# Laying two neighbouring columns of a pair side by side in the stack of products

## The chip, the cores and the metric

The kernel runs on one core of a Trainium2 chip. The metric is the device time of one execution in microseconds (us), as the median of several runs. The engines are called as in the profile: PE (TensorE, matrix products; PEld is its weight load), DVE (VectorE), ACT (ScalarE), POOL (GpSimd, which also issues the gathers) and SP (SyncE, which issues the plain loads).

## What is computed

A recommendation tower over 512 rows. For each row 32 embeddings of 64 numbers are gathered from 32 tables; every pair (i, j) of the 496 pairs of embeddings gives one number by a bilinear form with its own 64 x 64 kernel; these 496 numbers and 16 dense ones go through three dense layers.

```
e = stack([tbl_f[ids[:, f]] for f in range(32)], axis=1)          # 512 x 32 x 64
z = einsum('bne,hne,bnh->bn', e[:, ROW], kernel, e[:, COL])       # 512 x 496
h = relu(concat([z, dense_ctx]) @ W_top1 + b_top1)                # 512 x 512
h = relu(h @ W_top2 + b_top2)                                     # 512 x 256
y = h @ W_top3                                                    # 512 x 1
```

All data are float32.

## The kernel before

The 512 rows are four tiles of 128 rows, one row per partition. The 496 pairs are cut into 32 pieces. A piece belongs to two neighbouring embeddings (the halves of the piece) and takes 7 or 8 partners of each, so it holds 14 or 16 pairs of 64 products. For a piece PE multiplies the transposed embeddings of the two owners (tile `qt`) with the kernel columns of the piece and leaves 2 x 512 (or 2 x 448) numbers per row in the bank set `ps_t`, of which there are three (`SLOTS`); the function is `bilinear`, line 482. DVE multiplies them by the partners' embeddings, elementwise (`multiply`). What is left is to sum the 64 products of each pair, and that is shared out in two ways.

Twenty pieces of a tile are written into a ring of eight buffers (line 430) and summed along the row: by DVE itself (line 439), by POOL in halvings (line 290) with a last sum on DVE (line 445), and by ACT, one column at a time (line 362). The table `REDUCER` names DVE (V) or POOL (G) for each piece, `SHARE` how many columns ACT takes. These sums land in `z`, and PE transposes `z` (`turn_rows`, lines 508 to 510).

The other twelve pieces (a dot in `REDUCER`) are stacked: DVE writes their products into the tile `stack` (line 424), and PE sums them while it transposes, in `stack_sums` (line 500): for each e of the 64 it takes the columns of all pairs at this e as weights and adds the transposed block into one bank, for each half of the partitions separately. `stack_a` holds eight pieces, 128 columns, and is done in four steps of 16 values of e; `stack_b` holds four pieces, 64 columns, in two steps of 32. With two halves a tile has 256 such transposes, and the four tiles 1024, each with its own weight load. In the layout before, the tile is `[P, EMB, 16 * 12]`: the columns of all pairs at one e lie together, 192 words, and the products of one pair lie 192 words (768 bytes) apart.

The order is written out by hand. Every engine walks the pieces of a tile in the order `ORDER[t]`; between two pieces PE carries out the `side_steps`: turning embeddings (`turn`, line 467), the steps of `stack_a` in the second half of a tile, those of `stack_b` at the start of the next one, and in the next tile `turn_rows` and the steps of the tower (lines 520, 529, 535). ACT reads the results of these steps in the same order, between its shares: `qt` (line 312), the stacks (lines 316 to 324), the rows (lines 328 and 329). POOL gathers the embeddings of tile t + 1 (line 272) between its halvings of tile t, one gather between two steps of a halving. DVE does the last sum of a POOL piece four pieces later (`G_LAG`). In the last tile the stacked pieces come first (`STACK_FIRST`), both stacks are summed inside the tile, and the rows and the tower end the kernel.

A product waits for PE's piece, for its ring buffer (or, in the stack, for PE to have read the last tile's products) and for its embeddings. A step of a stack waits for the products of all its pieces.

Of the kernel before, what the change touches and what calls it, by code (L numbers as in the profile page):

```python
# [11 lines left out]
P = 128  # L12
FIELDS = 32
EMB = 64
# [42 lines left out]
def owner(piece):  # L57
    return 2 * (piece % 16)


def first_partner(piece):
    return 1 if piece < 16 else 9


def partners(piece):
    return 8 if piece < 24 else 7
# [10 lines left out]
def dlrm_tower(nc, dense, ids, tables, k_in, w1, b1, w2, b2, w3, ident_in, y_out):  # L77
# [14 lines left out]
    stack_slot = {piece: n for n, piece in enumerate(STACK_A + STACK_B)}  # L92
# [71 lines left out]
    with ExitStack() as ctx:  # L164
        def sb(name, shape, dt=FP32):
            return ctx.enter_context(nc.sbuf_tensor(name, shape, dt))
# [7 lines left out]
        k_sb = sb("k_sb", [P, KC])  # L174
        emb = sb("emb", [P, 2, FIELDS + WRAP, EMB])
        qt = sb("qt", [P, 2, FIELDS // 2 * P])
        stack = sb("stack", [P, EMB, 16 * len(stack_slot)])
        ring = sb("ring", [P, RING, 2 * BANK])
        w1_sb = sb("w1_sb", [P, A1, D1])
        w2_sb = sb("w2_sb", [P, A2, D2])  # L180
# [4 lines left out]
        ident = sb("ident", [P, P])  # L185
# [34 lines left out]
        def wait_emb(eng, t, g):  # L220
            eng.wait_ge(emb_here[t % 2][g], 16 * GROUP * (t // 2 + 1))
# [10 lines left out]
        @block.sync  # L232
        def _(sp):
            def load_kernel(c):
                lo = kcol[NEAR_FIRST[CHUNK * c]]
                hi = kcol[NEAR_FIRST[CHUNK * (c + 1)]] if c + 1 < NCHUNK else KC
                sp.dma_start(k_sb[:, lo:hi], k_in[:, lo:hi]).then_inc(k_here[c], 16)

            def wrap(t):

                for g in range(-(-WRAP // GROUP)):
                    wait_emb(sp, t, g)
                if t >= 2:
                    sp.wait_ge(mult_done, (t - 1) * NP)
                sp.dma_start(emb[:, t % 2, FIELDS:, :], emb[:, t % 2, 0:WRAP, :]).then_inc(wrap_here[t % 2], 16)

            sp.dma_start(ids_sb[:], ids).then_inc(ids_here, 16)
            sp.dma_start(ident[:], ident_in).then_inc(ident_here, 16)
            for c in range(NCHUNK):
                load_kernel(c)  # L250
            sp.dma_start(dense_sb[:], dense).then_inc(dense_here, 16)
            wrap(0)
            sp.dma_start(w1_sb[:], w1).then_inc(weights_here, 16)
            sp.dma_start(w2_sb[:], w2).then_inc(weights_here, 16)
            sp.dma_start(w3_sb[:], w3).then_inc(weights_here, 16)
            sp.dma_start(b1_sb[:], b1).then_inc(weights_here, 16)
            sp.dma_start(b2_sb[:], b2).then_inc(weights_here, 16)
            for t in range(1, TILES):
                wrap(t)
            sp.wait_ge(q_free, len(q_users))  # L260
            sp.dma_start(y_out, y_sb[:]).then_inc(y_stored, 16)
            sp.wait_ge(y_stored, 16)
# [123 lines left out]
        @block.vector  # L386
        def _(dve):
            seen = [-1]

            def wait_partners(t, k):  # L390

                piece = ORDER[t][k]
                top = owner(piece) + 1 + first_partner(piece) + partners(piece) - 1
                for g in range(seen[0] + 1, min(top, FIELDS - 1) // GROUP + 1):
                    wait_emb(dve, t, g)
                    seen[0] = g
                if top >= FIELDS:
                    dve.wait_ge(wrap_here[t % 2], 16 * (t // 2 + 1))

            def multiply(t, k):  # L400
                n = t * NP + k
                if k == 0:
                    seen[0] = -1
                    if t >= 2:
                        dve.wait_ge(z_full, z_place["rows", t - 2, 0] + 1)
                piece = ORDER[t][k]
                w = partners(piece) * EMB
                if stacked(t, k):
                    if t >= 1:
                        user = ("stack_a", t - 1, STACK_A_STEPS - 1) if piece in STACK_A else ("stack_b", t - 1, STACK_B_STEPS - 1)  # L410
                        dve.wait_ge(z_full, z_place[user] + 1)
                        dve.wait_ge(q_full, q_place[user] + 1)
                elif row_number[t, k] >= RING:
                    s, h = rows[row_number[t, k] - RING]
                    dve.wait_ge(vsum_done if REDUCER[s][h] == "V" else gfinal_done, reduced(REDUCER[s][h], s, h))
                    dve.wait_ge(asum_done, shared(s, h))
                wait_partners(t, k)
                dve.wait_ge(pairs_done, n + 1)
                windows = emb[:, t % 2, owner(piece) + first_partner(piece), :]
                bilinear = ps_t[:, n % SLOTS, :].rearrange("p (o c) -> p o c", o=2)[:, :, 0:w]  # L420
                if stacked(t, k):

                    col = 16 * stack_slot[piece]
                    dve.tensor_tensor(  # L424
                        stack[:, :, col:col + 16].rearrange("p e (o n) -> p o n e", o=2),
                        bilinear.rearrange("p o (n e) -> p o n e", e=EMB),
                        bass.AP(windows.tensor, windows.offset, [windows.ap[0], [EMB, 2], [EMB, w // EMB], [1, EMB]]),
                        ALU.mult).then_inc(mult_done, 1)
                else:
                    dve.tensor_tensor(  # L430
                        prod_of(t, k)[:, 0:2 * w].rearrange("p (o c) -> p o c", o=2), bilinear,
                        bass.AP(windows.tensor, windows.offset, [windows.ap[0], [EMB, 2], [1, w]]),
                        ALU.mult).then_inc(mult_done, 1)

            def sum_piece(t, k):
                dve.wait_ge(mult_done, t * NP + k + 1)
                src = prod_of(t, k)[:, 0:rest(t, k) * EMB].rearrange("p (n e) -> p n e", e=EMB)
                col = zcol[ORDER[t][k]]
                dve.tensor_reduce(z[:, t % 2, col:col + rest(t, k)], src, AX_X, ALU.add).then_inc(vsum_done, 1)  # L439

            def finish_halved(t, k):
                dve.wait_ge(gsum_step, HALVINGS * reduced("G", t, k))
                src = prod_of(t, k)[:, 0:rest(t, k) * EMB].rearrange("p (n e) -> p n e", e=EMB)
                col = zcol[ORDER[t][k]]
                dve.tensor_reduce(z[:, t % 2, col:col + rest(t, k)], src[:, :, 0:PART], AX_X, ALU.add).then_inc(gfinal_done, 1)

            for t in range(TILES):
                for k in range(NP):
                    multiply(t, k)
                    for lag, kind, do in ((1, "V", sum_piece), (G_LAG, "G", finish_halved)):  # L450
                        s, h = divmod(t * NP + k - lag, NP)
                        if s >= 0 and REDUCER[s][h] == kind:
                            do(s, h)
            for lag, kind, do in ((G_LAG, "G", finish_halved), (1, "V", sum_piece)):
                for h in range(NP - lag, NP):
                    if REDUCER[LAST][h] == kind:
                        do(LAST, h)

        @block.tensor
        def _(pe):  # L460
# [25 lines left out]
            def stack_sums(t, which, part):  # L486

                pieces, parts = (STACK_A, STACK_A_STEPS) if which == "stack_a" else (STACK_B, STACK_B_STEPS)
                if part == 0:
                    first = z_place[which, t, parts - 1]  # L490
                    if first:
                        pe.wait_ge(z_free, first)
                    pe.wait_ge(q_free, q_place[which, t, parts - 1])
                    pe.wait_ge(mult_done, t * NP + max(place[t][piece] for piece in pieces) + 1)
                lo = 16 * stack_slot[pieces[0]]
                m = 16 * len(pieces)
                for e in range(part * EMB // parts, (part + 1) * EMB // parts):
                    for half, bank in enumerate((ps_z, ps_q)):
                        on = slice(64 * half, 64 * half + 64)
                        last = pe.matmul(bank[0:m, 0:64], stack[on, e, lo:lo + m], ident[on, on], is_transpose=True,  # L500
                                         start=(e == 0), stop=(e == EMB - 1))
                        if e == EMB - 1:
                            last.then_inc(q_full if half else z_full, 1)
# [38 lines left out]
            for s in range(BLOCK // 2):  # L542
                two = emb[:, 0, 2 * s:2 * s + 2, :].rearrange("p f e -> p (f e)")
                last = pe.transpose(ps_q[:, s * P:(s + 1) * P], two, ident[:])  # L544
# [71 lines left out]
```

## Time and profile before

| what | value |
|---|---|
| time, three runs | 286.92, 287.62, 288.24 us; median 287.62 us |
| profiled execution | 289.45 us, its span 287.5 us |
| mean granted clock of TensorE | 0.917 of full speed |
| PE busy | 210.4 us, 73% of the span |
| DVE busy | 204.8 us, 71% |
| ACT busy | 170.6 us, 59% |
| POOL busy | 170.5 us, 59% |
| DVE, stacked products (line 424) | 92.3 us in 48 instructions |
| DVE, products into the ring (line 430) | 91.9 us in 80 instructions |
| PE, the stacks' transposes (line 500) | 37.3 us and 37.4 us in 512 instructions each |

The span runs from the first instruction to the last; the execution's time has a little more around it. Busy times of different engines overlap, and one engine's instructions can overlap among themselves by a little, so that shares are no sum of a path. In a timeline the bracket behind an instruction gives the time for which its engine was idle before it, and what ended that.

### The profile page before, as it was taken

The page shows a single profiled execution, that of the slowest core. Times are in us where ns is not written, and L with a number is a line of the kernel's source. Part 1 is how long each engine was busy: PE and PEld are TensorE (multiplying, and loading weights), DVE is VectorE, ACT ScalarE, POOL GpSimd, SP SyncE. Part 2 cuts the span into 40 slices and gives each one's busy share as a digit, 9 for nine tenths or more (in the row PEclk, how much of TensorE's full clock was granted, in tenths as well). Part 3 has the DMA queues.
Part 4 walks back from the last instruction along what each step waited for, and adds up shares of the span by engine and source line. Part 5 has one row for each costly group of instructions (what it writes and reads, how often), then busy time and mean ns, then how long its engine had stood idle before and what let it go on. Part 6 is the DMA issues. An engine that isn't in the chain of part 4 may idle for free.

```text
span 287.5 us, 5778 instructions
## 1 busy us (share of the span) xinstructions
PE 210.4 (73%) x1820; PEld 119.1 (41%) x1820; DVE 204.8 (71%) x208; ACT 170.6 (59%) x1279; POOL 170.5 (59%) x231
## 2 busy tenths in 40 slices
PE   0045786569769899969798999630796997969284
PEld 0021321146345455633554556310363652647073
DVE  0007699929976989997699899970369499974900
ACT  1003556568974676997737779970333164798912
POOL 5777777789988687898867789887020102440000
PEclk9999599979988999997799999995598899997959
DMA  6997811112011010121110112111000000000000
GB/s 223 393 387 272 284 25 29 30 24 89 19 22 23 16 23 19 23 86 21 26 18 19 21 18 86 24 22 23 5 2 0 0 1 0 6 0 3 0 0 0
DMA packets 8159, 16.39 MB, mean 57 GB/s; under 512 B 3009, under 2 KB 3265, under 8 KB 8002
## 3 DMA queue, kind: packets, MB, share of 16 engines
q1 hardware_dynamic: 4034, 11.84, 11.1%
q0 software_dynamic: 4096, 4.20, 7.5%
q8 instruction: 14, 0.23, 0.3%
q14 instruction: 15, 0.12, 0.1%
HBM read 14.06 MB, written 0.00 MB: 49 GB/s over the span
## 4 chain that ended last, share of the span: by engine, by line
PE 44%; DVE 18%; POOL 14%; ACT 12%; issue 8%; DMA 3%; DVEq 1%
PE ps_t L482 24%; POOL emb L272 11%; ACT ring L362 10%; DVE stack L424 8%; DVE ring L430 7%; PE ps_q L520 7%; PE ps_z L500 4%; POOL ring L290 3%; PE ps_q L500 3%; DVE z L439 3%; PE ps_q L529 3%; DMA emb<-tbl,ids_sb 3%; PE ps_q L467 2%; DMA ids_sb<-ids 1%; ACT h_t L336 0%
## 5 line engine op out<-in xcount | busy, mean ns | idle before, releaser
L362 ACT ACTIVATE ring<-ring 128x64 f32<-128x64 f32 x603 | 144.8, 243 | 57.2 <-DVE ring L430 57.1
L482 PE MATMUL ps_t<-k_sb,qt 64*128 64x512 f32 (+1 forms) x512 | 139.6, 654 | 16.0 <-DVE stack L424 6.5
L272 POOL DMA_INDIRECT emb<-tbl,ids_sb x128 | 121.9, 952 | 31.0 <-issue 27.8
L430 DVE TENSOR_TENSOR ring<-ps_t,emb 128x1024 f32<-128x1024 f32 (+1 forms) x80 | 91.9, 1164 | 38.5 <-DMA emb<-tbl,ids_sb 23.3
L362 ACT ACTIVATION_READ_ACCUMULATOR ring<-ring 128x1 f32 x603 | 113.7, 189 | 0.0
L424 DVE TENSOR_TENSOR stack<-ps_t,emb 128x1024 f32<-128x1024 f32 x48 | 92.3, 1933 | 29.4 <-PE ps_t L482 29.3
L290 POOL TENSOR_TENSOR ring<-ring 128x256 f32<-128x256 f32 (+5 forms) x99 | 48.4, 492 | 55.4 <-DVE ring L430 53.1
L482 PEld LDWEIGHTS ps_t<-k_sb,qt 64*128 64x128 f32 x512 | 48.4, 204 | 68.7 <-issue 58.2
L500 PEld LDWEIGHTS ps_z<-ident,stack 64*128 64x128 f32 (+1 forms) x512 | 36.2, 131 | 25.5 <-issue 18.0
L500 PE MATMUL ps_z<-ident,stack 64*128 64x64 f32 (+1 forms) x512 | 37.3, 230 | 11.7 <-DVE stack L424 5.1
L500 PE MATMUL ps_q<-ident,stack 64*128 64x64 f32 (+1 forms) x512 | 37.4, 231 | 0.0
L500 PEld LDWEIGHTS ps_q<-ident,stack 64*128 64x128 f32 (+1 forms) x512 | 36.2, 131 | 0.0
L439 DVE TENSOR_REDUCE z<-ring 128x8 f32<-128x512 f32 (+2 forms) x47 | 30.4, 649 | 0.0
L312 ACT ACTIVATE qt<-ps_q 128x512 f32<-128x512 f32 x16 | 9.3, 581 | 27.1 <-PE ps_q L544 16.4
L467 PE MATMUL ps_q<-ident,emb 128*128 128x128 f32 x60 | 10.5, 301 | 19.5 <-DMA emb<-tbl,ids_sb 13.0
L520 PE MATMUL ps_q<-zt,w_sb 128*128 128x128 f32 x128 | 19.7, 320 | 3.4 <-issue 3.4
L520 PEld LDWEIGHTS ps_q<-zt,w_sb 128*128 128x128 f32 x128 | 18.3, 230 | 8.4 <-issue 8.4
L467 PEld LDWEIGHTS ps_q<-ident,emb 128*128 128x128 f32 x60 | 6.7, 148 | 31.1 <-issue 31.1
L544 PE MATMUL ps_q<-ident,emb 128*128 128x128 f32 x4 | 1.1, 428 | 17.3 <-DMA emb<-tbl,ids_sb 17.3
L336 ACT ACTIVATE h_t<-ps_q,b_sb 128x128 f32<-128x128 f32 x16 | 4.6, 367 | 14.8 <-PE ps_q L520 14.8
L529 PE MATMUL ps_q<-h_t,w_sb 128*128 128x128 f32 x64 | 8.2, 281 | 1.3 <-ACT h_t L336 1.3
L529 PEld LDWEIGHTS ps_q<-h_t,w_sb 128*128 128x128 f32 x64 | 7.4, 191 | 3.8 <-ACT h_t L336 2.2
(24 smaller groups left out, 28.3 us busy)
## 6 DMA issues: line engine op xcount, KB each, us to landing
k_sb<-k_in SPq DMA_DIRECT2D x10, 512.0 KB, 8.0
emb<-tbl,ids_sb POOLq DMA_INDIRECT x128, 2.5
k_sb<-k_in SPq DMA_DIRECT2D x4, 480.0 KB, 16.2
emb<-emb SPq DMA_DIRECT2D x4, 480.0 KB, 3.3
w_sb<-w SPq DMA_DIRECT2D x1, 1024.0 KB
k_sb<-k_in SPq DMA_DIRECT2D x2, 448.0 KB, 14.2
w_sb<-w SPq DMA_DIRECT2D x1, 512.0 KB
ids_sb<-ids SPq DMA_DIRECT2D x1, 64.0 KB, 1.8
```

What stands on the lines that cost most here:

```text
L272: pool.indirect_dma_start(emb[:, t % 2, f, :], None, tables[f], bass.IndirectOffsetOnAxis(ap=ids_sb[:, t, f:f + 1], axis=0),).then_inc(emb ...
L290: pool.tensor_tensor(v[:, :, 0:w], v[:, :, 0:w], v[:, :, w:2 * w], ALU.add).then_inc(gsum_step, 1)
L312: act.activation(qt[:, t % 2, g * BANK:(g + 1) * BANK], ps_q[:], ACT.Copy).then_inc(q_free, 1)
L362: last = act.activation(src, src, ACT.Copy, accum_out=z[:, t % 2, col:col + 1])
L424: dve.tensor_tensor(stack[:, :, col:col + 16].rearrange("p e (o n) -> p o n e", o=2), bilinear.rearrange("p o (n e) -> p o n e", e=EMB), b ...
L430: dve.tensor_tensor(prod_of(t, k)[:, 0:2 * w].rearrange("p (o c) -> p o c", o=2), bilinear, bass.AP(windows.tensor, windows.offset, [windo ...
L439: dve.tensor_reduce(z[:, t % 2, col:col + rest(t, k)], src, AX_X, ALU.add).then_inc(vsum_done, 1)
L467: last = pe.transpose(ps_q[:, s * P:(s + 1) * P], two, ident[:])
L482: last = pe.matmul(ps_t[:, n % SLOTS, half * BANK:half * BANK + w], qt[on, t % 2, s * P:(s + 1) * P], k_sb[on, kcol[piece]:kcol[piece] + w ...
L500: last = pe.matmul(bank[0:m, 0:64], stack[on, e, lo:lo + m], ident[on, on], is_transpose=True, start=(e == 0), stop=(e == EMB - 1))
L520: last = pe.matmul(ps_q[:, m * P:(m + 1) * P], w1_sb[:, a, m * P:(m + 1) * P], zt[:, a, :], start=(a == 0), stop=(a == A1 - 1))
L529: last = pe.matmul(ps_q[:, m * P:(m + 1) * P], w2_sb[:, a, m * P:(m + 1) * P], h1_t[:, a * P:(a + 1) * P], start=(a == 0), stop=(a == A2 - 1))
```

## The change

The tile `stack` gets the shape `[P, 32, 192, 2]` for `[P, 64, 192]`: the products of a pair at e = 2i and 2i + 1 lie side by side, and the pairs of words of all 192 columns follow each other. DVE's stacked product writes two words together, then goes on 1536 bytes further; its inputs are read in the same order as before, written with one dimension more. A transpose of the stacks reads its 128 or 64 weight columns at every second word, 8 bytes apart, where they were adjacent. The order of the work, the waits and all other instructions are as they were, and the tile has the same size.

```
-        stack = sb("stack", [P, EMB, 16 * len(stack_slot)])
+        stack = sb("stack", [P, EMB // 2, 16 * len(stack_slot), 2])
...
                     dve.tensor_tensor(
-                        stack[:, :, col:col + 16].rearrange("p e (o n) -> p o n e", o=2),
-                        bilinear.rearrange("p o (n e) -> p o n e", e=EMB),
-                        bass.AP(windows.tensor, windows.offset, [windows.ap[0], [EMB, 2], [EMB, w // EMB], [1, EMB]]),
+                        stack[:, :, col:col + 16, :].rearrange("p e (o n) r -> p o n e r", o=2),
+                        bilinear.rearrange("p o (n e r) -> p o n e r", r=2, e=EMB // 2),
+                        bass.AP(windows.tensor, windows.offset, [windows.ap[0], [EMB, 2], [EMB, w // EMB], [2, EMB // 2], [1, 2]]),
                         ALU.mult).then_inc(mult_done, 1)
...
-                        last = pe.matmul(bank[0:m, 0:64], stack[on, e, lo:lo + m], ident[on, on], is_transpose=True,
+                        last = pe.matmul(bank[0:m, 0:64], stack[on, e // 2, lo:lo + m, e % 2], ident[on, on], is_transpose=True,
                                          start=(e == 0), stop=(e == EMB - 1))
```

## Rows read from the trace of the kernel before

**Rows 1.** Waits of POOL, 95 to 120 and 150 to 200 us: total, times, longest

```profile
POOL ring L290 <- DVE ring L430: 3.9, 4, 1.9
...
POOL ring L290 <- DVE ring L430: 4.6, 4, 2.6
```

**Rows 2.** Timeline of PE: start us, us, instruction, idle before and releaser

```profile
83.28 0.21 PE L500 MATMUL ps_z<-ident,stack 64*64 64x64 f32 x1 [2.10 <-DVE stack L424]
...
97.23 1.13 PE L482 MATMUL ps_t<-k_sb,qt 64*128 64x512 f32 x4 [0.83 <-DVE stack L424]
...
125.96 0.65 PE L482 MATMUL ps_t<-k_sb,qt 64*128 64x448 f32 x2 [0.43 <-DVE ring L430]
...
128.82 0.30 PE L467 MATMUL ps_q<-ident,emb 128*128 128x128 f32 x1 [1.84 <-ACT zt L318]
...
139.49 0.28 PE L500 MATMUL ps_z<-ident,stack 64*64 64x64 f32 x1 [1.78 <-DVE stack L424]
...
202.53 0.45 PE L467 MATMUL ps_q<-ident,emb 128*128 128x128 f32 x1 [12.97 <-DMA emb<-tbl,ids_sb]
...
207.80 0.22 PE L500 MATMUL ps_z<-ident,stack 64*64 64x64 f32 x1 [0.47 <-DVE stack L424]
...
221.09 0.49 PE L520 MATMUL ps_q<-zt,w_sb 128*128 128x128 f32 x1 [2.62 <-issue]
...
245.63 0.24 PE L500 MATMUL ps_z<-ident,stack 64*128 64x64 f32 x1 [0.70 <-DVE stack L424]
...
257.37 0.21 PE L500 MATMUL ps_z<-ident,stack 64*64 64x64 f32 x1 [2.35 <-ACT zt L316]
```

**Rows 3.** Timeline of DVE, end of tile 0 and start of tile 1

```profile
81.12 0.21 DVE L445 TENSOR_REDUCE z<-ring 128x7 f32<-128x56 f32 x1 [0.21 <-POOL ring L290]
...
93.91 1.21 DVE L430 TENSOR_TENSOR ring<-ps_t,emb 128x1024 f32<-128x1024 f32 x1
```

**Rows 4.** Groups by line and shape: busy us, mean ns of one, idle before

```profile
L424 DVE TENSOR_TENSOR stack<-ps_t,emb 128x1024 f32<-128x1024 f32 x48 | 92.3, 1933 | 29.4 <-PE ps_t L482 29.3
L430 DVE TENSOR_TENSOR ring<-ps_t,emb 128x1024 f32<-128x1024 f32 x48 | 58.0, 1219 | 31.0 <-DMA emb<-tbl,ids_sb 23.3 <-PE ps_t L482 7.5
...
L430 DVE TENSOR_TENSOR ring<-ps_t,emb 128x896 f32<-128x896 f32 x32 | 34.1, 1081 | 7.6 <-PE ps_t L482 7.6
```

**Rows 5.** Timeline of DVE in tile 3

```profile
213.53 3.67 DVE L424 TENSOR_TENSOR stack<-ps_t,emb 128x1024 f32<-128x1024 f32 x2 [0.71 <-PE ps_t L482]
...
235.33 1.94 DVE L424 TENSOR_TENSOR stack<-ps_t,emb 128x1024 f32<-128x1024 f32 x1 [0.36 <-PE ps_t L482]
...
238.94 3.66 DVE L424 TENSOR_TENSOR stack<-ps_t,emb 128x1024 f32<-128x1024 f32 x2
242.46 1.20 DVE L430 TENSOR_TENSOR ring<-ps_t,emb 128x1024 f32<-128x1024 f32 x1
243.58 1.91 DVE L424 TENSOR_TENSOR stack<-ps_t,emb 128x1024 f32<-128x1024 f32 x1
...
246.04 3.48 DVE L430 TENSOR_TENSOR ring<-ps_t,emb 128x1024 f32<-128x1024 f32 x3
```

**Rows 6.** Timeline of PE inside stack_b of tile 0 and stack_a of tile 1

```profile
88.63 0.22 PE L500 MATMUL ps_z<-ident,stack 64*64 64x64 f32 x1
...
88.96 0.22 PE L500 MATMUL ps_z<-ident,stack 64*64 64x64 f32 x1
...
115.08 0.22 PE L500 MATMUL ps_q<-ident,stack 64*128 64x64 f32 x1
...
115.58 0.22 PE L500 MATMUL ps_q<-ident,stack 64*128 64x64 f32 x1
```

**Rows 7.** Timeline of POOL, the first of four waits in tiles 1 and 2

```profile
95.20 0.72 POOL L290 TENSOR_TENSOR ring<-ring 128x256 f32<-128x256 f32 x1 [1.86 <-DVE ring L430]
...
151.22 0.72 POOL L290 TENSOR_TENSOR ring<-ring 128x256 f32<-128x256 f32 x1 [2.56 <-DVE ring L430]
```

**Rows 8.** Timeline of ACT, a start of its shares in tile 3

```profile
218.28 0.26 ACT L362 ACTIVATE ring<-ring 128x64 f32<-128x64 f32 x1 [5.47 <-DVE ring L430]
```

## The prediction

> **What bounds the kernel now.** I read the busy shares first: PE 73%, DVE 71%, ACT and POOL 59% of the span. No engine fills it, so the question is which wait ends last in each stretch. The waits of POOL come next. Before 90 us it never waits for DVE; between 95 and 120 us (tile 1) it waits 3.9 us for DVE's products, between 150 and 200 us (tile 2) 4.6 us, in four pieces each [rows 1], and otherwise goes from one gather or halving to the next. The last gather of tile 3 lands just before the PE transposes that waited 12.97 us for it [rows 2]. So up to 202.5 us the end is set by POOL, and a faster DVE can pull tile 3's start forward by 3.9 + 4.6 = 8.5 us and not more, whatever it saves in busy time. The reader sees the same coupling from the other side at the end of tile 0, where DVE has to wait 0.21 us for POOL's halving [rows 3]: it is already as far ahead as POOL lets it be.
>
> After 202.5 us POOL has time to spare, and the timeline of PE shows the chain: it waits for DVE's stacked products at 207.80, for something behind them at 221.09, for the last stacked product at 245.63, and for ACT at 257.37 [rows 2]. From about 247 us ACT sums its shares without a gap, and the tail behind it holds no stacked product.
>
> **The change part by part.** Counts of instructions, semaphores and DMAs stay. What changes is where 48 products are written and how 1024 weight loads read them.
>
> *The writing.* A stacked product of 1024 elements takes 1933 ns, one of the same 1024 elements into the ring 1219 ns, one of 896 elements 1081 ns [rows 4]. The last two give 1.08 ns per element and 115 ns fixed; the stacked one then pays (1933 - 115)/1024 = 1.77 ns per element. The operands have the same shapes and order; the difference is that each element goes 768 bytes beyond the one before. In the new layout two elements go side by side. Ends: 1.93 us, if nothing changes, and 1.22 us, since a destination in pairs has no reason to beat a contiguous one. I take the low end: a place now costs 1.77 ns, and a pair needs 2 x 1.08 = 2.16 ns to be computed, so one place per pair fits under the arithmetic. If it added up instead (half the surcharge), the product would take 1.58 us. The pace counts rather than the duration, since neighbours overlap a little: two stacked products in a row take (242.46 - 238.94)/2 = 1.76 us each, three ring products (3.48 - 1.22)/2 = 1.13 us from start to start [rows 5]. I count 0.63 us for each of the 48, 30 us of DVE time in all.
>
> The Trainium skill (Vector Engine (DVE) Microarchitecture Reference, Measured stream behaviour on trn2) says that a port keeps its full rate when its elements come in runs of at least two adjacent 4-byte words from an 8-byte boundary, and gives 1.71 ns per column for a destination that hops at every element. The trace's 1.77 agrees with the latter, and by the rule the low end is right.
>
> *The reading.* Each weight load now takes 128 (first stack) or 64 (second stack) columns at every second word. The trace shows them contiguous only: eight pairs of transposes from 115.08 to 115.58, 62.5 ns a pair with 128 columns, and six from 88.63 to 88.96, 55 ns with 64 [rows 6]. Half the columns shorten the pace by 12% only, so mostly something other than the columns sets it. Ends: no extra time (nothing less is read, so no gain), or 1.77 ns a column, what DVE pays for a place. I take no extra time, by the nearest row, the same columns from the same partitions; no work hides a surcharge, and both higher prices are rivals below.
>
> Here two pages of the Trainium skill disagree. The rule above, if it held for TensorE's port as well, speaks against the change, because a weight word's next neighbour is no longer adjacent. SBUF — State Buffer, Specifications (TRN2), asks for two hits in a 16-byte line for full bandwidth, which a step of 8 bytes still has; by that the load costs nothing. No row here shows either.
>
> **The sum**, against the profiled execution (289.45 us; span 287.5 and 1.95 around it).
>
> 1. *Tile 0.* Between 33 and 57 us DVE gets ahead by six products x 0.63 = 3.8 us, and POOL takes it back by the wait at 81.12 [rows 3]. What stays is the tile's last stacked product, on which PE's second stack waits 2.10 us at 83.28 [rows 2]: tile 1 starts 0.63 us earlier.
> 2. *Tile 1.* POOL's first wait, 1.86 us at 95.20 [rows 7], is for the ring product at 93.91 [rows 3], behind the third piece's stacked product: 0.63 + 0.63 = 1.26 us go, 0.60 stay. PE loses its wait of 0.83 us for a stacked product at 97.23 [rows 2] and is then without a gap until POOL's other three waits (3.9 - 1.86 = 2.0 us). Each of those products depends on PE, which is 0.63 + 0.83 = 1.46 us earlier, and on DVE, which no longer falls behind PE; POOL, at first only 1.26 us earlier, finds them done. POOL gains 1.26 + 2.0 = 3.3 us. ACT's shares of the tile's second half, which start on the product that ends the last of these waits, move with it, and so does PE's wait for ACT at 128.82 [rows 2].
> 3. *Tile 2.* It starts 3.3 us earlier, and two stacked products close before it (PE waits 1.78 us for the last at 139.49, [rows 2]) bring about 1.1 more: 4.4; with the third piece's product 5.0. POOL, 3.3 earlier, had waited 2.56 us there [rows 7]; 5.0 - 3.3 = 1.7 of it go. The other three waits, 4.6 - 2.56 = 2.0 us, go as in tile 1. POOL is now 3.3 + 1.7 + 2.0 = 7.0 us earlier, and so are the transposes of 202.53.
> 4. *Tile 3.* 0.47 us at 207.80 goes [rows 2]. The two stacked products at 213.53 [rows 5] stand before the ring product whose shares on ACT start at 218.28 [rows 8], and behind these ACT evacuates what PE waits for at 221.09 [rows 2]: 2 x 0.63 = 1.26 us. PE then sets the pace until 235. From 235.33 DVE does, with four stacked products (235.33, two at 238.94, 243.58) [rows 5] before the first stack at 245.63 [rows 2]: 4 x 0.63 = 2.52 us, and ACT's unbroken run starts that much earlier. Together 4.25 us.
>
> 7.0 + 4.25 = 11.2 us: 278.2 us for the profiled execution. The median of the runs, 287.62, lies 1.83 below that execution, so **276.4 us** against the median, 3.9% faster. Of 30 us saved on DVE some 19 end up hidden behind POOL, PE and ACT.
>
> **The rivals.**
> - *The weight load doubles* (125 ns a pair with 128 columns, about 62 with 64): 64 pairs x 62.5 ns = 4.0 us a tile in the first stack, 64 x 7 ns = 0.45 in the second. Before ACT's release at 128.82 PE has 1.84 - (3.3 - 1.46) = 0 us to spare, and the 0.43 us that it waits for DVE at 125.96 [rows 2]: tile 2 starts 3.5 us later than in step 3, so POOL loses 1.5 there in place of 5.0, and 2.0 as before, 3.5 for 7.0. In tile 3 the wait of 2.35 us at 257.37 [rows 2] covers part: 4.0 - 2.35 + 0.45 = 2.1 of the 4.25 go. 3.5 + 2.15 = 5.6: 282.0 us. For it: 62.5 against 55 ns says that 128 columns already reach the pace. Against: no row shows a load that its reading holds up.
> - *The weight load pays 1.77 ns for every column*, the slower side: 227 ns a pair, 10.5 us a tile in the first stack, and 113 ns, 3.7 us, in the second. Tile 1 starts about 7 us later (14.2 less the 3.8 won in tile 0 and the products after it), tile 2 another 11, and the end another 11 (10.5 - 2.35 + 2 x 3.7 - 4.25): 29 us, so 317 us. It decides from about 6 us a tile, some 1.05 ns per column, where the gain is used up. For it: DVE's port shows this price for single words. Against: the load takes 128 columns in at most 62.5 ns now, 0.49 ns each, so its port is not DVE's.
>
>   This is the case of the Trainium skill's rule on adjacent words (Vector Engine (DVE) Microarchitecture Reference, Measured stream behaviour on trn2), carried over to another port.
> - *Half the surcharge stays* (1.58 us a product): half of every term, 282.0 us. For it: the price is per place. Against: the 2.16 ns that a pair needs anyway.
> - *The change doesn't do what it says*: the pair pattern has one dimension more, and a product stays at 1.93 us; 287.6 us.
> - *More*: POOL loses all its 8.5 us: 8.5 + 4.25 = 12.75, 274.9 us.
>
> **How the numbers follow.** My forecast 0.58 (274 to 279 by itself); doubled load 0.15; half the surcharge 0.06; more 0.04; no effect 0.07; the load at 1.77 ns 0.10. A measurement of this kernel can tell about 0.5%, 1.4 us, from no change. Faster: 0.58 + 0.15 + 0.06 + 0.04 = 0.83; same 0.07; slower 0.10. The range from 272 to 285 leaves out the last two cases, 0.17; its low end lies below the 274.9 because each of some ten terms is read to a few tenths of a us.
>
> **What would show it.** Right: stacked products of 1.2 us; pairs of transposes still 62 and 55 ns apart; POOL's waits for DVE before tile 3 about 1.5 us in place of 8.5; tile 3's transposes near 195.5 us; its first stack near 234 us. Wrong: products above 1.5 us, or a pair of transposes above 100 ns. A tile 3 that starts at 195 and ends as late as before would mean that ACT, not DVE, sets its last third.

## The result, and the profile after

278.51 us (median of four runs, 276.55 to 279.38) against 287.27 (286.13 to 288.24) for the kernel before on the same chip: ratio 0.969, 95% interval 0.962 to 0.975, so 3.1% faster. The forecast was 276.4 us with a range of 272 to 285. The profiled execution after took 279.38 us, its span 276.3.

The head of the page after (busy us, share of the span, instructions; then the granted clock of TensorE in 40 slices):

```profile
span 276.3 us, 5778 instructions
PE 216.0 (78%) x1820; PEld 130.9 (47%) x1820; DVE 175.8 (64%) x208; ACT 170.6 (62%) x1279; POOL 170.4 (62%) x231
PEclk9999699979997999999999999997579999999969
```

DVE loses 29 busy us (204.8 before) for 11.2 us of span; weight loads (PEld, 119.1 us before) gain 11.8. The groups by shape, beside [rows 4]:

```profile
L424 DVE TENSOR_TENSOR stack<-ps_t,emb 128x1024 f32<-128x1024 f32 x48 | 58.2, 1219 | 38.9 <-PE ps_t L482 38.9
L430 DVE TENSOR_TENSOR ring<-ps_t,emb 128x1024 f32<-128x1024 f32 x48 | 58.0, 1216 | 36.3 <-DMA emb<-tbl,ids_sb 23.9 <-PE ps_t L482 12.1
...
L500 PEld LDWEIGHTS ps_z<-ident,stack 64*128 64x128 f32 x256 | 32.9, 213 | 11.2 <-issue 6.6 <-ACT qt L312 4.6
...
L500 PEld LDWEIGHTS ps_z<-ident,stack 64*64 64x64 f32 x256 | 18.1, 146 | 8.5 <-issue 8.5
```

A stacked product now takes as long as one into the ring: the whole surcharge is gone. A weight load of 128 columns takes 213 ns; with adjacent columns it is 144, one of 64 columns 146 against 123 (first experiment, same shapes). Next POOL's waits for DVE from 90 to 200 us, in total and one by one, beside [rows 1, 7]:

```profile
POOL ring L290 <- DVE ring L430: 2.4, 5, 0.8
```

```profile
94.27 0.74 POOL L290 TENSOR_TENSOR ring<-ring 128x256 f32<-128x256 f32 x1 [0.80 <-DVE ring L430]
...
107.19 0.73 POOL L290 TENSOR_TENSOR ring<-ring 128x256 f32<-128x256 f32 x1 [0.60 <-DVE ring L430]
...
113.60 0.74 POOL L290 TENSOR_TENSOR ring<-ring 128x256 f32<-128x256 f32 x1 [0.27 <-DVE ring L430]
...
159.46 0.73 POOL L290 TENSOR_TENSOR ring<-ring 128x256 f32<-128x256 f32 x1 [0.50 <-DVE ring L430]
```

8.5 us have become 2.4 (the fifth piece is 0.26 us at 165.87). Why these remain is seen on DVE, whose ring product at 105.90 is the one awaited at 107.19:

```profile
76.42 0.21 DVE L445 TENSOR_REDUCE z<-ring 128x7 f32<-128x56 f32 x1 [1.35 <-POOL ring L290]
...
81.24 0.21 DVE L445 TENSOR_REDUCE z<-ring 128x7 f32<-128x56 f32 x1 [0.95 <-POOL ring L290]
...
104.16 1.23 DVE L424 TENSOR_TENSOR stack<-ps_t,emb 128x1024 f32<-128x1024 f32 x1 [1.54 <-PE ps_t L482]
...
105.90 1.21 DVE L430 TENSOR_TENSOR ring<-ps_t,emb 128x1024 f32<-128x1024 f32 x1
```

At the end of tile 0 DVE waits 1.35 and 0.95 us for POOL, so it is as far ahead as POOL allows. Up to 104.16 it stands still for 1.54 us until PE delivers: POOL waits for DVE by name, but DVE is only passing on PE's time. PE's timeline, beside [rows 2, 6]:

```profile
56.41 0.32 PE L500 MATMUL ps_z<-ident,stack 64*128 64x64 f32 x1
...
56.88 0.33 PE L500 MATMUL ps_z<-ident,stack 64*128 64x64 f32 x1
...
82.73 0.24 PE L500 MATMUL ps_z<-ident,stack 64*64 64x64 f32 x1 [2.16 <-DVE stack L424]
...
88.59 0.22 PE L500 MATMUL ps_z<-ident,stack 64*64 64x64 f32 x1
...
89.08 0.22 PE L500 MATMUL ps_z<-ident,stack 64*64 64x64 f32 x1
...
113.73 0.28 PE L500 MATMUL ps_z<-ident,stack 64*128 64x64 f32 x1
...
114.57 0.28 PE L500 MATMUL ps_z<-ident,stack 64*128 64x64 f32 x1
...
127.62 0.66 PE L467 MATMUL ps_q<-ident,emb 128*128 128x128 f32 x4
...
136.00 0.24 PE L500 MATMUL ps_z<-ident,stack 64*64 64x64 f32 x1 [1.12 <-DVE stack L424]
...
196.77 1.09 PE L467 MATMUL ps_q<-ident,emb 128*128 128x128 f32 x4 [12.12 <-DMA emb<-tbl,ids_sb]
...
214.50 2.02 PE L520 MATMUL ps_q<-zt,w_sb 128*128 128x128 f32 x16 [2.32 <-issue]
...
234.86 0.30 PE L500 MATMUL ps_z<-ident,stack 64*128 64x64 f32 x1
...
247.52 0.22 PE L500 MATMUL ps_z<-ident,stack 64*64 64x64 f32 x1
```

Seven pairs of transposes with 128 columns take 0.84 us, 120 ns a pair (62.5 before); eight with 64 columns take 0.49, 61 ns (55 before). The wait for ACT before the turn (1.84 us before) is gone at 127.62: PE now works through it. Tile 3's transposes start at 196.77, 5.76 us earlier; from there to the end it takes 79.5 us, before 85.0.

The chain of work that ended last, by engine in shares of the span, before and then after:

```profile
PE 44%; DVE 18%; POOL 14%; ACT 12%; issue 8%; DMA 3%; DVEq 1%
```

```profile
POOL 42%; PE 39%; issue 11%; DVE 4%; DMA 2%; ACT 1%; DVEq 0%; POOLq 0%
```

Before, the chain runs from 22 to about 172 us through PE, DVE and ACT, and through POOL's gathers from there to tile 3. After, DVE has nearly left it: POOL holds it up to 81 us, from 114 to 146 and from 166 to tile 3, and PE in the two stretches between.

### The profile page after: what moved, and what is told of

Same layout as the page of the kernel before. It is cut to its first block, busy times and chain, and to the rows that moved or that the text cites. A ratio compares the mean times of both kernels' runs of the same rounds, so it can differ in the third digit from the quotient of the medians.

```text
span 276.3 us, 5778 instructions
## 1 busy us (share of the span) xinstructions
PE 216.0 (78%) x1820; PEld 130.9 (47%) x1820; DVE 175.8 (64%) x208; ACT 170.6 (62%) x1279; POOL 170.4 (62%) x231
## 4 chain that ended last, share of the span: by engine, by line
POOL 42%; PE 39%; issue 11%; DVE 4%; DMA 2%; ACT 1%; DVEq 0%; POOLq 0%
POOL emb L272 33%; PE ps_t L482 20%; POOL ring L290 9%; PE ps_q L520 6%; PE ps_z L500 5%; PE ps_q L529 3%; PE ps_q L500 3%; DVE ring L430 2%; PE ps_q L467 1%; DVE z L439 1%; DMA emb<-tbl,ids_sb 1%; DVE stack L424 1%; DMA ids_sb<-ids 1%; ACT h_t L336 0%; PE ps_q L535 0%
## 5 line engine op out<-in xcount | busy, mean ns | idle before, releaser
L482 PE MATMUL ps_t<-k_sb,qt 64*128 64x512 f32 (+1 forms) x512 | 133.8, 638 | 9.7 <-ACT qt L312 5.1
L424 DVE TENSOR_TENSOR stack<-ps_t,emb 128x1024 f32<-128x1024 f32 x48 | 58.2, 1219 | 38.9 <-PE ps_t L482 38.9
L290 POOL TENSOR_TENSOR ring<-ring 128x256 f32<-128x256 f32 (+5 forms) x99 | 48.3, 492 | 48.1 <-DVE ring L430 45.6
L500 PEld LDWEIGHTS ps_z<-ident,stack 64*128 64x128 f32 (+1 forms) x512 | 51.0, 179 | 19.7 <-issue 15.1
L500 PE MATMUL ps_z<-ident,stack 64*128 64x64 f32 (+1 forms) x512 | 51.0, 256 | 7.6 <-ACT qt L312 4.4
L500 PE MATMUL ps_q<-ident,stack 64*128 64x64 f32 (+1 forms) x512 | 51.1, 256 | 0.0
L500 PEld LDWEIGHTS ps_q<-ident,stack 64*128 64x128 f32 (+1 forms) x512 | 51.0, 179 | 0.0
L520 PEld LDWEIGHTS ps_q<-zt,w_sb 128*128 128x128 f32 x128 | 16.8, 213 | 8.3 <-issue 8.3
L520 PE MATMUL ps_q<-zt,w_sb 128*128 128x128 f32 x128 | 18.0, 301 | 3.3 <-issue 3.3
L445 DVE TENSOR_REDUCE z<-ring 128x8 f32<-128x64 f32 (+1 forms) x33 | 6.8, 207 | 4.7 <-POOL ring L290 4.7
```

The lines of the kernel that those rows point to most:

```text
L290: pool.tensor_tensor(v[:, :, 0:w], v[:, :, 0:w], v[:, :, w:2 * w], ALU.add).then_inc(gsum_step, 1)
L424: dve.tensor_tensor(stack[:, :, col:col + 16, :].rearrange("p e (o n) r -> p o n e r", o=2), bilinear.rearrange("p o (n e r) -> p o n e r" ...
L482: last = pe.matmul(ps_t[:, n % SLOTS, half * BANK:half * BANK + w], qt[on, t % 2, s * P:(s + 1) * P], k_sb[on, kcol[piece]:kcol[piece] + w ...
L500: last = pe.matmul(bank[0:m, 0:64], stack[on, e // 2, lo:lo + m, e % 2], ident[on, on], is_transpose=True, start=(e == 0), stop=(e == EMB ...
L520: last = pe.matmul(ps_q[:, m * P:(m + 1) * P], w1_sb[:, a, m * P:(m + 1) * P], zt[:, a, :], start=(a == 0), stop=(a == A1 - 1))
```

## The experiments

The first four shared one chip and 11 runs of the kernel before (median 286.15 us), the last four another (286.9).

**1. The writing alone.** The products stay in pairs, and the weights are read adjacent.

```
-  ... stack[on, e // 2, lo:lo + m, e % 2] ...
+  ... stack[on, e // 2, :, :].rearrange("p c r -> p (c r)")[:, 2 * lo + e % 2 * m:2 * lo + e % 2 * m + m] ...
```

> The changed kernel, except that each transpose of the stacks reads adjacent words again (the same words of the tile, each once, but a pass takes both words of half the columns instead of one word of all; the sums of the stacked pairs are therefore not the reference's). Both theories: products into the stack stay at 1.22 us, pairs of transposes go back to about 62 ns (128 columns) and 55 ns (64). Theory 1, the slower load (120 ns a pair) made PE the bound of the second halves of tiles 1 and 2 and so held back part of the gain: tile 3's transposes come 1 to 2 us before 196.8, the whole is 1.5 to 3 us below the changed kernel, about 276 us, which is what was forecast for a free reading. Theory 2, ACT's shares hide the slower load: within 0.7 us of the changed kernel, about 278.5 us, and the missing part of the gain is lost elsewhere.

Measured: 278.63 us, ratio 0.9705 (0.9661 to 0.9749). The first row below is its loads by shape, the others PE's timeline:

```profile
L500 PEld LDWEIGHTS ps_z<-ident,stack 64*128 64x128 f32 x256 | 19.0, 144 | 9.6 <-issue 5.0 <-ACT qt L312 4.6
```

```profile
126.39 0.63 PE L467 MATMUL ps_q<-ident,emb 128*128 128x128 f32 x4 [2.49 <-ACT zt L318]
...
135.54 0.28 PE L500 MATMUL ps_z<-ident,stack 64*64 64x64 f32 x1 [2.16 <-DVE stack L424]
...
196.62 1.09 PE L467 MATMUL ps_q<-ident,emb 128*128 128x128 f32 x4 [11.29 <-DMA emb<-tbl,ids_sb]
...
213.28 3.65 PE L520 MATMUL ps_q<-zt,w_sb 128*128 128x128 f32 x16 [2.32 <-issue]
```

The loads are short again (a step of the first stack takes 1.16 us instead of 2.02), and nothing comes of it. Four steps a tile save 3.4 us; of these PE waits 2.49 for ACT at 126.39, and at tile 3 it is 0.15 us ahead of the changed kernel: up to there POOL, which waits 2.5 us for DVE as before, sets the time. At the tower it is 1.22 us ahead (213.28 for 214.50), and the tower, 3.65 us for 2.02, takes that back. On the same chip the strided load of experiment 3 gives 278.25 us: the theory that the load costs 1.5 us or more falls.

**2. The reading alone.** The kernel before, with its stack cut in two tiles and weights taken at every second word.

```
...
+  words = stack_tile[pieces[0]][:, :, :].rearrange("p (e two) c -> p e (two c)", two=2)
...
-  ... stack[on, e, lo:lo + m] ...
+  ... words[on, e // 2, e % 2::2] ...
```

> The kernel before, its stack cut into one tile for the eight pieces and one for the four, and each transpose reading every second word of two rows of its tile, so products still go to single places (the sums of the stacked pairs are not the reference's). Both theories: products stay near 1.93 us, pairs of transposes go to about 120 and 61 ns. Theory 1, PE is the bound there: 64 x 58 ns = 3.7 us a tile of added load, of which some 2 us are covered in tiles 1 and 2 and about 2 in tile 3; 289 to 293 us, 2 to 5 above the kernel before. Theory 2, hidden under ACT: within 0.7 us of the kernel before, 287.3 us.

Measured: 289.77 us, ratio 1.0103 (1.0058 to 1.0149). By shape, and PE's timeline at tile 1's start:

```profile
L427 DVE TENSOR_TENSOR stack_a<-ps_t,emb 128x1024 f32<-128x1024 f32 x32 | 62.0, 1936 | 14.2 <-PE ps_t L485 14.2
...
L503 PEld LDWEIGHTS ps_z<-ident,stack_a 64*128 64x128 f32 x256 | 33.0, 214 | 11.8 <-issue 6.9 <-ACT qt L315 4.5
```

```profile
85.97 0.29 PE L503 MATMUL ps_z<-ident,stack_b 64*64 64x64 f32 x1 [1.79 <-DVE stack_b L427]
```

Products and loads are each as intended, and the second stack starts 2.7 us later than in [rows 2]. Here the load costs 3.6 us. PE's later pieces delay a DVE that has no slack with its long products: in this trace DVE waits 1.33 us for PE before its product at 68.04 and 1.27 before the one at 75.04 (0.27 and nothing in the kernel before), and then runs without a gap to the tile's last stacked product, at 83.95 for 81.25. The two halves do not add up: 0.9705 x 1.0103 = 0.980, both together gave 0.969.

**3. Four products together.** The same with runs of four, so that the load's columns stand 16 bytes apart.

```
+  stack = sb("stack", [P, EMB // 4, 16 * len(stack_slot), 4])
...
+  ... stack[on, e // 4, lo:lo + m, e % 4] ...
```

> The changed kernel with four neighbouring columns of a pair together in place of two: products are written in runs of 4 words, weight columns are read every 16 bytes. Both theories: products 1.22 us. Theory A, the reading pays by 16-byte lines (two columns of a line came for 1.88 ns): a column now costs about 1.88 ns, 240 ns a pair with 128 columns and 120 ns with 64; 7.7 us a tile more in the first stack and 3.8 in the second than in the changed kernel, 300 to 315 us. Theory B, the reading pays by 8 bytes, or for any column that isn't adjacent: 120 and 61 ns as with a step of two words, and 278.5 us within 1 us.

Measured: 278.25 us, ratio 0.9705 (0.9649 to 0.9761); products 1219 ns, and the load:

```profile
L500 PEld LDWEIGHTS ps_z<-ident,stack 64*128 64x128 f32 x256 | 32.9, 212 | 11.7 <-issue 7.1 <-ACT qt L312 4.6
```

212 ns at 16 bytes and 213 at 8, and a pair of transposes takes 120 ns in both: between these two steps the price of a column that is not adjacent does not grow.

**4. Pairs from an odd word.** The stack begins one word later; nothing else changes.

```
+  stack_at = sb("stack", [P, EMB * 16 * len(stack_slot) + 2])
+  stack = stack_at[:, 1:1 + EMB * 16 * len(stack_slot)].rearrange("p (e c r) -> p e c r", c=16 * len(stack_slot), r=2)
```

> The changed kernel with the stack moved up by one word (4 bytes), so that each pair of words written together begins 4 bytes past a multiple of 8. Theory A, any two adjacent words are written as one place: products stay at 1.22 us, time 278.5 us. Theory B, only an aligned pair is one place: half of the pairs, or all, cost two places; products between 1.4 and 1.95 us, and the time goes up by 3 to 9 us. The reading is at every second word in both, 120 and 61 ns a pair.

Measured: 282.44 us (two runs, 281.16 and 283.72), ratio 0.9851 (0.9778 to 0.9925).

```profile
L425 DVE TENSOR_TENSOR stack<-ps_t,emb 128x1024 f32<-128x1024 f32 x48 | 72.0, 1508 | 36.4 <-PE ps_t L483 36.4
```

Less the 115 ns fixed this is 1.36 ns per element, between 1.08 for aligned pairs and 1.77 for single words. So not any two adjacent words do; but if every such pair cost two places it would be 1.77, and if half of them did 1.43, and why it is 1.36 stays open. It also comes near the rival "half the surcharge stays", with the slower load on top: 1508 ns against its 1580, and a ratio of 0.985 against its 0.980 (282.0 to 287.62).

**5 and 6. Fewer halvings on POOL.** If POOL sets tiles 1 and 2, its halvings are what to give to DVE, which now has room. In tiles 0 to 2, 13 of the 26 POOL pieces go to DVE, then all.

```
...
-    "G.V.G.V.G.V.G.V.GVGVGV.GV.GV.GV.",
+    "V.V.G.V.V.V.G.V.VVGVVV.GV.VV.GV.",   (tiles 1 and 2, half)
+    "V.V.V.V.V.V.V.V.VVVVVV.VV.VV.VV.",   (all)
...
```

> The changed kernel with 13 of the 26 pieces that POOL halves in tiles 0 to 2 (3 of 6, 5 of 10, 5 of 10) given to DVE, which sums them along the row. Theory 1, POOL sets tile 3's start and DVE now has time to spare: a piece less spares POOL about 1.3 us (0.73 + 0.47 + 0.33 of halvings, less the longer gaps between gathers that are not interleaved), so tile 3's transposes come some 10 to 15 us before 196.8, as far as PE allows (it waited 12 us there), and the time falls to 264 to 270 us. Theory 2, PE is the bound of tiles 1 and 2 already and the wait for POOL only hides it: tile 3 starts at most 3 us earlier, 275 to 278 us.

> The changed kernel with all 26 pieces that POOL halves in tiles 0 to 2 given to DVE. Theory 1: POOL only gathers there, its last gather ends near 165 us and sets nothing; DVE has 26 x (0.58 - 0.12) = 12 us more to do, of the 30 that the change spared it. PE, or PE and DVE in turn, are the bound; tile 3's transposes come without a wait for a gather, and the time is 262 to 268 us, no better than with 13 pieces or 3 us better. Theory 2, as with 13 pieces: 275 to 278 us, or more if DVE falls behind.

Measured: half, 274.06 us, ratio 0.9575 (0.951 to 0.9639), which neither theory expected; all, 264.27 us (263.11 to 265.87), ratio 0.9237 (0.9184 to 0.929). POOL's waits for DVE with half of them, from 60 us to tile 3's transposes:

```profile
POOL ring L290 <- DVE ring L430: 12.8, 10, 2.4
```

POOL's halvings shrink by 18.7 busy us (48.3 to 29.6), but its waits for DVE grow from 2.4 to 12.8: its order of gathers and halvings is fixed, and each remaining halving holds the gathers behind it until the product comes. Tile 3 starts only 5.4 us earlier (191.35). Without halvings POOL waits for DVE once up to tile 3, 11.71 us before 134.22, until tile 1's products let go of the embeddings' buffer, and its last gather is issued by 173.9, 10 us before the PE transposes at 183.76, which now wait for ACT (1.57 us). The head of the page:

```profile
span 261.4 us, 5700 instructions
PE 211.8 (81%) x1820; PEld 128.7 (49%) x1820; DVE 186.2 (71%) x208; ACT 171.3 (66%) x1279; POOL 131.5 (50%) x153
```

PE's wait of 12.12 us for the gathers is gone, POOL is busy half of the time, and PE 81%. This version beats both kernels. With PE this full the strided load may cost time again; no run shows it.

**7. Adjacent loads, twice.** The first experiment with every transpose of the first stack issued twice, so that PE works as long as after the change.

```
...
+  for again in range(2 if which == "stack_a" else 1):
...
```

> The kernel with the changed writing and adjacent weight words (sums not the reference's), with each transpose of the first stack issued twice, so that PE spends about 124 ns at each pair in place of 62, as much as the strided load takes. Theory 1, PE's longer work costs about 3 us and gives as much back, since PE then doesn't fall to half its granted clock at the second stack and at the tower: as the changed kernel and as the kernel with adjacent words, 278 to 279 us, and the granted clock goes from 0.92 back to 0.935 or more; tile 3's first 16 tower matmuls take 2.0 us, not 3.7. Theory 2, both are within the noise because neither touches the path: time as well within 0.7 us, but the clock stays at 0.92 and the tower at 3.7 us. Theory 3, PE's time is on the path: 280.5 to 283 us.

Measured: 277.43 us, ratio 0.9681 (0.9622 to 0.9739). Windows (us, busy time with instructions of PE, PEld, DVE, ACT, POOL, granted clock, DMA): of the first experiment and then of this one, the stretch before the turn in tile 2, the second stack behind it and the tower of tile 3:

```profile
120.00:130.00 10.00, 7.51 (x68) 4.22 (x66) 8.54 (x12) 10.00 (x83) 8.94 (x14) 1.00 0.21 60
...
135.50:138.80 3.30, 3.26 (x66) 3.29 (x68) 1.56 (x2) 1.81 (x17) 2.93 (x5) 0.58 0.11 22
...
213.30:216.90 3.60, 3.60 (x18) 3.39 (x18) 0.12 (x1) 0.00 (x0) 0.00 (x0) 0.53 0.00 0
```

```profile
120.00:130.00 10.00, 10.00 (x160) 6.93 (x156) 7.72 (x10) 8.66 (x68) 8.92 (x14) 1.00 0.21 61
...
136.20:138.30 2.10, 2.04 (x66) 2.08 (x68) 1.56 (x2) 1.71 (x16) 1.92 (x3) 1.00 0.08 20
...
213.40:215.50 2.10, 2.05 (x18) 1.96 (x18) 0.19 (x1) 0.00 (x0) 0.00 (x0) 1.00 0.00 0
```

More work, and no time more. PE fills the stretch in which it had waited 2.49 us for ACT, and the same 64 transposes of the second stack behind it run at the full 2.4 GHz in 2.0 us, where in the first experiment, near the lower level of 1.2 GHz and after 2.16 us of waiting (here 1.12), they took 3.3. That more work on PE covers a wait and is repaid by the granted clock is thereby shown for the second stack, as PE's own time: tile 3 starts at 196.14 here and at 196.62 in the first experiment. For the tower the clock differs in the same way, but PE stood idle for the same 2.32 us before it in both; what lowers it there stays open.

**8. The old layout without halvings.** The table of experiment 6 in the kernel before.

> The kernel before (products to single places, adjacent weight words) with all 26 pieces that POOL halves in tiles 0 to 2 given to DVE. Theory 1, the change is worth more where POOL does not hold it back, because DVE is then the bound without it: DVE has 204.8 + 12 us to do, with 30 us more than in the new layout in the same path; 283 to 290 us, 15 to 25 us above the new layout with the same shares. Theory 2, DVE is not the bound even so: within 10 us of the new layout with the same shares.

Measured: 279.09 us (277.97 to 279.6), ratio 0.9749 (0.968 to 0.9817): faster than expected. PE's waits over the whole span:

```profile
PE ps_t L482 <- DVE stack L424: 9.5, 15, 1.3
PE ps_t L482 <- DVE ring L430: 6.1, 15, 0.6
PE ps_z L500 <- DVE stack L424: 6.0, 4, 2.2
```

POOL held the old kernel back too, by about 7.8 us (286.9 - 279.1). With POOL out of the way PE waits 21.6 us for DVE's products, against 7.1 in experiment 6, and there the layout is worth 279.09 - 264.27 = 14.8 us, against 8.8 beside the halvings: just under what the first theory wanted, and more than the second allowed.

## Why the prediction was right, and where not

**The writing** came as forecast: 1.22 us. That a pair hides the price of its place is borne out by the time (1219 ns), with a condition that the forecast named only by the page: the pair has to start at an even word (1.36 ns otherwise; neither one nor two places a pair give that). The Trainium skill (Vector Engine (DVE) Microarchitecture Reference, Measured stream behaviour on trn2) states the 8-byte boundary; its 1.30 ns for odd pairs was measured on two sources, the 1.36 here on a destination. Its 1.71 ns for a hopping destination is for hops of 4 KiB, the 1.77 here for hops of 768 bytes.

**The reading** did not. I took no extra time, and 128 columns cost 120 ns a pair: the load of the rival "doubles" (125 ns) came true, and 64 columns with its 62 ns. Its price of 5.6 us did not. I had charged 3.5 us for a later tile 2; PE did lose its slack before the turn, but POOL's own gathers set tile 3, so that adjacent loads reach it only 0.15 us earlier (experiment 1). In tile 3 the slower tower took back what adjacent loads had won; that this follows from the load is not shown. And the load is not what the forecast lacks: with adjacent loads, as it had assumed, the ratio was 0.9705 (0.9661 to 0.9749), and it had said 0.961. The Trainium skill (SBUF — State Buffer, Specifications (TRN2)) asks for two hits in 16 bytes, which would make the load free at a step of 8 bytes and dearer at 16. The measured 213 ns, for 144 adjacent, is not free, and 212 ns at 16 bytes is no dearer.

**Steps 1 to 3** (tiles 0 to 2): 7.0 us forecast, 5.76 measured. The product itself gave what it should: the second stack of tile 0 is 0.55 us earlier (forecast 0.63), POOL's first wait 1.86 is 0.80 (forecast 0.60). The sentence that failed is that POOL "finds them done" at its other waits. In the kernel before these lines are DVE's product and POOL's wait for it:

```profile
107.81 1.20 DVE L430 TENSOR_TENSOR ring<-ps_t,emb 128x1024 f32<-128x1024 f32 x1
```

```profile
109.09 0.73 POOL L290 TENSOR_TENSOR ring<-ring 128x256 f32<-128x256 f32 x1 [1.23 <-DVE ring L430]
```

The product came 1.9 us earlier than before (105.90 for 107.81), since it hangs on PE's piece. POOL stood ready 1.27 us earlier (106.59 for 107.86), and to lose its wait of 1.23 as well it would have needed the product 2.5 us earlier. So 0.60 us stay there, 0.27 at 113.60, and 0.50 and 0.26 in tile 2: 2.4 us left for the forecast's 1.5.

**Step 4** (tile 3): 4.25 us forecast, 5.44 measured. Up to the tower 0.83 us came instead of 0.47 + 1.26 = 1.73: the first step of the second stack, which began at once instead of after a wait, now ran for the most part at a granted clock of 0.50 and took PE 2.69 us (201.39 to 204.08), where before, at 1.00, it took 1.79 (207.80 to 209.59). From the tower's end to the first stack it was 2.55 us (forecast 2.52): PE's four waits for DVE there, 2.64 in all, are gone. Behind the stack 0.43 came, not forecast. The remaining 1.63 us are the tower: the same 16 matmuls took 3.65 us before and 2.02 after, at these granted clocks (before, then after):

```profile
221.10:224.80 3.70, 3.70 (x18) 3.51 (x20) 1.42 (x1) 0.00 (x0) 0.00 (x0) 0.54 0.00 0
```

```profile
214.50:216.50 2.00, 2.00 (x18) 1.88 (x18) 0.14 (x1) 0.00 (x0) 0.00 (x0) 1.00 0.00 0
```

**The sum** of the span, 11.2 us forecast and 11.2 measured, thus holds by luck: two misses of 1.2 us cancel, and the 1.63 us of the tower are a clock that nobody forecast. The 2.1 us between 276.4 and 278.51 lie outside it: around the span the execution took 3.1 us instead of 1.95, and the profiled execution stood 0.87 us above its median instead of 1.83. That offset I had carried over as a constant; it is none. Nor are these spans typical ones: the four executions after have spans from 274.5 to 276.6 us, and between the medians the change is worth 8.8 us, not 11.2.

**The bound**: POOL's gathers set the start of tile 3, as the first part had it, but not alone. In the kernel before, once the first gathers are in, POOL holds the chain only from about 172 us, and after the change PE holds it in the first halves of tiles 1 and 2, which is where POOL's 2.4 us of waiting stay. About 20 us of DVE's gain were hidden. Experiments 6 and 8 show that POOL's halvings hide part of them: without them the layout is worth 14.8 us instead of 8.8. The rest stays hidden even so; in experiment 6 PE makes up 69% of the chain that ended last.

## What to carry to other kernels

Before giving a busy engine less work, see who waits for whom at the stretch's end: here 29 us taken from DVE were worth 8.8 us beside POOL's halvings and 14.8 without them, and moving the halvings onto the freed engine brought another 14 (7.8 where it was not freed). If a chain mixes work of two kinds on one queue in fixed order (gathers and halvings), taking out half of one kind can come back mostly as waits: here half of the halvings brought 4.5 us beside the change, all of them 14. A strided read that doubles a load's pace need not be mended where the engine would wait anyway; in the kernel before, where DVE had no slack behind PE, the same read cost 3.6 us.

## What the runs showed of the hardware

- A transposing weight load at single words, 8 or 16 bytes apart, paces at 0.94 ns per column (120 ns for 128), and with 128 columns it does so at either clock: 118 ns a pair from 56.41 to 56.88 above, where the granted clock was 0.50. With 64 columns the clock shows: 61 ns a pair at full clock, 106 ns over 14 pairs from 201.48 us of the changed kernel, at 0.50. Adjacent loads do change with it: 62.5 ns a pair at full clock [rows 6], 107 ns over three pairs of the kernel before at 0.50:

```profile
60.78 0.31 PE L500 MATMUL ps_q<-ident,stack 64*128 64x64 f32 x1
...
61.10 0.31 PE L500 MATMUL ps_q<-ident,stack 64*128 64x64 f32 x1
```

- The surcharge of a hopping destination on DVE goes with runs of two 4-byte words (1219 ns), no further with four (1219 ns), and 40% of it stays when the pair starts at an odd word: (1508 - 1219)/(1933 - 1219).
- Doubling the first stack's transposes, 512 matmuls and loads more, cost no time (277.43 against 278.63 us on different chips, ratios 0.9681 and 0.9705): the mean granted clock of the profiled executions rose from 0.920 to 0.932.
